# Three weighted sums of a GRU step: normalised inside the sum, or multiplied first and normalised after

## The chip, the cores and the metric

The kernel runs on one core of one Trainium2 chip. The metric is device time in microseconds (us). The kernel before takes 4612.37 us, the median of 3 runs from 4610.79 to 4615.42.

## The reference, cut to what matters

The model has four pairs of blocks over x of shape (2, 512, 128). Only the first block is touched: a GRU over 512 steps for 2 sequences, which at every step attends over 77 context words.

```python
def step(h, x_t):                       # h (2, 128), enc_hiddens (2, 77, 128)
    combined = concatenate([broadcast(h), enc_hiddens], axis=2)
    score = tanh(einsum('bsk,kh->bsh', combined, W_att))
    score = einsum('bsh,h->bs', score, V_att[:, 0])
    attn = softmax(score, axis=-1)
    context = einsum('bs,bsh->bh', attn, enc_hiddens)
    inp = concatenate([x_t, context], axis=1)
    gz, gr, gh = split(inp @ Wi + b, 3, axis=1)
    rz, rr, rh = split(h @ Uh, 3, axis=1)
    z = sigmoid(gz + rz); r = sigmoid(gr + rr)
    hh = tanh(gh + r * rh)
    return z * h + (1 - z) * hh
```

The other blocks (mixtures of experts, attention, a slot attention) come after it and depend on its output.

## The kernel before, in words

The 128 hidden features lie on the 128 partitions, so h of one sequence is one column. A unit is one step of one sequence: 512 steps by 2 sequences make 1024 units, and unit n works for sequence n mod 2. The two sequences don't depend on each other, but all units run in one fixed order on every engine; nothing is scheduled at run time. Engines wait for each other through semaphores.

What does not depend on h is computed ahead: `gx` (x times its part of Wi, with the bias) and `encw` (the context words times their part of Wi, three gates by 77 words). So `context @ Wi` becomes, for each gate, a sum over 77 words of attention weight times `encw`. A sigmoid is computed as a tanh of half its argument: r is (1 + tanh)/2, and `uh_h` holds half of the candidate's Uh.

One unit:

- TensorE waits for h (`h_ready`), adds h's part to the attention argument (line 255), computes h times Uh for the candidate and r (257, 258), waits for tanh, computes the scores on all partitions at once (261), then h times Uh for z (262, which signals `u_ps`), the next context part (247) and one matmul on zeros (267) that nobody reads.
- ScalarE, in this order: tanh of unit n (275), the two gates of unit n-1 (279), the candidate of unit n-1 (283), exp of unit n with the sum over words as accumulator `total` (288). So the exp of a unit stands behind the candidate of the unit before it.
- VectorE, per unit: the reciprocal of `total` (315), a copy of the candidate's recurrent product (316), three custom reductions (297) for r, z and the candidate, each of which sums `encw` times `expo` over 77 words with `inv` as scale and `rec` as start value and reads its accumulator out into `pre`. Then, once the gates are there, two one-column operations for the new h (324, 326), half of the next unit's h (303), the new h itself (333, waits for the candidate), and `rec` of the next unit (308: recurrent product plus `gx`).

In the trace a VectorE operation with an accumulator is two instructions: the operation and the reading of the accumulator. Names in the rows carry a number ahead (I-190hist is the tile `hist`, the history of h). After the change the numbers shift by one or so: I-206pre becomes I-205pre.

Of the kernel before, what the change touches and what calls it, by code (L numbers as in the profile page):

```python
# [16 lines left out]
P = 128  # L17
# [3 lines left out]
S = 77  # L21
# [163 lines left out]
def recurrence(nc, k, small, nT, hist):  # L185
# [9 lines left out]
    with ExitStack() as ctx:  # L195
# [3 lines left out]
        uh_h = sbuf(ctx, nc, "uh_h", [P, P])  # L199
        tanh_s = sbuf(ctx, nc, "tanh_s", [P, B, S])  # L200
        expo = sbuf(ctx, nc, "expo", [P, B, S])
        junk = sbuf(ctx, nc, "junk", [P, 8, S])
        v2 = {n: sbuf(ctx, nc, n, [P, B]) for n in "total inv rh hh half zc zh".split()}
        total, inv, rh, hh, half, zc, zh = v2.values()
        rec, pre = (sbuf(ctx, nc, n, [P, B, 3]) for n in ("rec", "pre"))
# [33 lines left out]
        with stage(nc, "h_ready att_ps tanh_done scores exp_done u_ps inv_done rec rh_done half_done "  # L239
                       "pre_gates pre_h gates_done hh_done zc_done zh_done") as (block, s):  # L240
            units = [(t, b) for t in range(T) for b in range(B)]
            NU = len(units)

# [25 lines left out]
            @block.scalar  # L269
            def _(e):  # L270
                for n in range(NU + 1):
                    if n < NU:
                        t, b = units[n]
                        e.wait_ge(s.att_ps, n + 1)
                        e.activation(tanh_s[:, b, :], att[b][:, 0:S], ACT.Tanh).then_inc(s.tanh_done, 1)  # L275
                    if n:
                        t, b = units[n - 1]
                        e.wait_ge(s.pre_gates, 2 * n)
                        e.activation(gate_t[:, b, :], pre[:, b, Z:H], ACT.Tanh, scale=0.5).then_inc(s.gates_done, 1)  # L279
                        e.wait_ge(s.pre_h, n)  # L280
                        e.wait_ge(s.gates_done, n)
                        e.wait_ge(s.rh_done, n)
                        e.activation(hh[:, b:b + 1], gate_t[:, b, R:R + 1], ACT.Tanh, scale=rh[:, b:b + 1],  # L283
                                     bias=pre[:, b, H:H + 1]).then_inc(s.hh_done, 1)
                    if n < NU:
                        t, b = units[n]
                        e.wait_ge(s.scores, n + 1)
                        e.activation(expo[:, b, :], sco[b][:, 0:S], ACT.Exp,
                                     accum_out=total[:, b:b + 1]).then_inc(s.exp_done, 1)

            @block.vector
            def _(e):
                for b in range(B):
                    e.tensor_copy(hist[:, b:b + 1, 0], g_("h0")[:, b:b + 1]).then_inc(s.h_ready, 1)

                def gate(g, b):
                    return e.tensor_tensor_reduce(junk[:, 2 * g + b, :], encw[:, g, b, :], expo[:, b, :],  # L297
                                                  inv[:, b:b + 1], rec[:, b, g:g + 1], ALU.mult, ALU.add,
                                                  pre[:, b, g:g + 1])

                def halve(n):
                    t, b = units[n]
                    e.tensor_scalar(half[:, b:b + 1], hist[:, b:b + 1, t], 0.5, None, ALU.mult).then_inc(s.half_done, 1)
# [6 lines left out]
                e.wait_ge(s.h_ready, 1)  # L310
                halve(0)
                recurrent_part(0)
                for n, (t, b) in enumerate(units):
                    e.wait_ge(s.exp_done, n + 1)
                    e.reciprocal(inv[:, b:b + 1], total[:, b:b + 1]).then_inc(s.inv_done, 1)
                    e.tensor_copy(rh[:, b:b + 1], rec_ps[b][:, H * wide:H * wide + 1]).then_inc(s.rh_done, 1)
                    e.wait_ge(s.inv_done, n + 1)
                    e.wait_ge(s.rec, n + 1)
                    gate(R, b).then_inc(s.pre_gates, 1)
                    gate(Z, b).then_inc(s.pre_gates, 1)  # L320
                    gate(H, b).then_inc(s.pre_h, 1)
                    e.wait_ge(s.gates_done, n + 1)
                    e.wait_ge(s.half_done, n + 1)
                    e.scalar_tensor_tensor(zh[:, b:b + 1], gate_t[:, b, Z:Z + 1], 1.0, half[:, b:b + 1], ALU.add,
                                           ALU.mult).then_inc(s.zh_done, 1)
                    e.tensor_scalar(zc[:, b:b + 1], gate_t[:, b, Z:Z + 1], -0.5, 0.5, ALU.mult, ALU.add).then_inc(s.zc_done, 1)
                    if n + 1 < NU:
                        e.wait_ge(s.h_ready, n + 2)
                        halve(n + 1)
                    e.wait_ge(s.hh_done, n + 1)  # L330
                    e.wait_ge(s.zc_done, n + 1)
                    e.wait_ge(s.zh_done, n + 1)
                    e.scalar_tensor_tensor(hist[:, b:b + 1, t + 1], hh[:, b:b + 1], zc[:, b:b + 1], zh[:, b:b + 1],  # L333
                                           ALU.mult, ALU.add).then_inc(s.h_ready, 1)
                    if n + 1 < NU:
                        recurrent_part(n + 1)

# [2566 lines left out]
```

## Time and profile before

| | |
|---|---|
| median of the runs | 4612.37 us |
| span of the profiled execution | 4611.5 us |
| stretch of the recurrence in it | about 31 to 1900 us |
| one unit in it | 1.82 us |
| VectorE busy in that stretch | 1668.78 of 1869.00 us |
| ScalarE busy in that stretch | 1060.39 of 1869.00 us |
| granted TensorE clock in that stretch | 1.00 (2.4 GHz) |

The profiled execution has a span (from its first to its last instruction) and no separate time of its own here; the span lies 0.9 us under the median of the runs, so either can stand for the other. The page's chain that ended last stops after the last block and doesn't reach into the recurrence. There one unit repeats 1024 times with hardly any change, so a timeline of one unit tells more than any share of the span.

### The profile page before, as it was taken

Reading aid. Unit: us, or ns where it says so; the run is one execution under the profiler, and the core shown is the slowest. Engines: PE = TensorE matmul, PEld = TensorE weight load, DVE = VectorE, ACT = ScalarE, POOL = GpSimd, SP = SyncE. Lnnn points to the kernel's source line nnn. Section 1 sums busy time; section 2 is a strip of 40 time slices with the busy share of each in tenths; the row PEclk is TensorE's granted clock in tenths of the full one; section 3 lists DMA queues with packets and bytes.
Section 4 is the critical chain, followed back from the end, with each engine's and each line's share of the span. In section 5 each row is a group of like instructions: output and inputs, shape, how many; then the busy total and the mean of one; then the engine's idle time right before and its main releaser. Section 6 shows DMA issues by size and latency. Waiting matters only on the chain. (4 is left out here: it accounts for less than half of the span.)

```text
span 4611.5 us, 83547 instructions
## 1 busy us (share of the span) xinstructions
PE 4031.0 (87%) x24597; PEld 2622.9 (57%) x24597; DVE 3249.7 (70%) x16939; ACT 2277.7 (49%) x7483; POOL 407.0 (9%) x338
## 2 busy tenths in 40 slices
PE   8999999999999999876888888888887346979897
PEld 6888888888888888653333333333333223644456
DVE  7888888888888888665666666666664455456543
ACT  5555555555555555432655555555555222236432
POOL 0000000000000000011111111111111010024310
PEclk9999999999999999886988888888888667989998
DMA  0000000000000000012122222222220002500001
GB/s 30 2 2 2 2 2 2 2 2 2 2 2 2 2 2 2 15 43 69 27 50 54 50 54 50 54 50 54 49 51 17 5 4 72 139 30 6 11 10 42
DMA packets 92091, 121.98 MB, mean 26 GB/s; under 512 B 28292, under 2 KB 75583, under 8 KB 91396
## 3 DMA queue, kind: packets, MB, share of 16 engines
q1 hardware_dynamic: 91651, 116.82, 10.0%
q8 instruction: 191, 3.13, 0.3%
q14 instruction: 249, 2.03, 0.1%
HBM read 85.42 MB, written 30.53 MB: 25 GB/s over the span
## 5 line engine op out<-in xcount | busy, mean ns | idle before, releaser
L297 DVE CUSTOM_DVE_ANT_0 I-197junk<-I-193encw,I-196expo,I-205rec 128x77 f32<-128x77 f32 x3072 | 945.6, 356 | 7.0
L1335 DVE TENSOR_REDUCE I-41263nmax<-ps 128x1 f32<-128x512 f32 x768 | 500.9, 686 | 201.8 <-PE ps L1003 192.0
L1223 ACT ACTIVATE I-41266prob<-ps 128x512 f32<-128x512 f32 x768 | 428.4, 595 | 238.1 <-PE ps L1040 235.5
L275 ACT ACTIVATE I-195tanh_s<-ps 128x77 f32<-128x77 f32 x1024 | 241.3, 236 | 594.9 <-PE ps L255 594.9
L255 PEld LDWEIGHTS ps<-I-190hist,I-49small 128*128 128x128 f32 x2048 | 304.6, 188 | 298.3 <-DVE I-190hist L333 298.3
L255 PE MATMUL ps<-I-190hist,I-49small 128*128 128x77 f32 x2048 | 456.4, 304 | 0.2
L261 PE MATMUL ps<-I-195tanh_s,I-49small 128*128 128x77 f32 x2048 | 454.6, 304 | 0.0
L262 PE MATMUL ps<-I-190hist,I-49small 128*128 128x128 f32 x2048 | 439.5, 296 | 0.0
L257 PE MATMUL ps<-I-190hist,I-194uh_h 128*128 128x128 f32 x2048 | 439.5, 296 | 0.0
L283 ACT ACTIVATE I-201hh<-I-207gate_t,I-206pre,I-200rh 128x1 f32<-128x1 f32 x1024 | 395.5, 386 | 88.0 <-DVE I-206pre L297 0.2
L1003 PE MATMUL ps<-I-41257kS,I-41256qS 96*128 96x512 bf16 x768 | 346.2, 470 | 83.0 <-DVE I-41263nmax L1335 58.0
L258 PE MATMUL ps<-I-190hist,I-49small 128*128 128x128 f32 x2048 | 393.9, 273 | 0.0
L267 PE MATMUL ps<-I-191zeros 128*128 128x512 bf16 x1024 | 388.1, 379 | 0.0
L333 DVE SCALAR_TENSOR_TENSOR I-190hist<-I-201hh,I-203zc,I-204zh 128x1 f32<-128x1 f32 x1024 | 225.2, 220 | 193.3 <-ACT I-201hh L283 193.3
L247 PE MATMUL ps<-I-49small 128*128 128x77 f32 x2048 | 350.7, 253 | 1.4 <-PEq L73 1.4
L261 PEld LDWEIGHTS ps<-I-195tanh_s,I-49small 128*128 128x128 f32 x2048 | 304.6, 188 | 27.7
L247 PEld LDWEIGHTS ps<-I-49small 128*128 128x128 f32 x2048 | 310.7, 192 | 1.6 <-issue 1.6
L257 PEld LDWEIGHTS ps<-I-190hist,I-194uh_h 128*128 128x128 f32 x2048 | 311.0, 192 | 0.0
L262 PEld LDWEIGHTS ps<-I-190hist,I-49small 128*128 128x128 f32 x2048 | 310.9, 192 | 0.0
L258 PEld LDWEIGHTS ps<-I-190hist,I-49small 128*128 128x128 f32 x2048 | 310.8, 192 | 0.0
L1040 PE MATMUL ps<-I-41256qS,I-41257kS 128*128 128x512 bf16 x768 | 277.9, 399 | 34.7 <-ACT I-41266prob L1223 23.9
L279 ACT ACTIVATE I-207gate_t<-I-206pre 128x2 f32<-128x2 f32 x1024 | 209.3, 204 | 127.3 <-DVE I-206pre L297 1.1
(542 smaller groups left out, 7062.9 us busy)
## 6 DMA issues: line engine op xcount, KB each, us to landing
I-41256qS<-parts SPq DMA_DIRECT2D x96, 192.0 KB, 4.9
parts<-I-41275room SPq DMA_DIRECT2D x36, 384.0 KB, 2.5
parts<-I-41275room SPq DMA_DIRECT2D x36, 256.0 KB, 2.1
I-41257kS<-parts SPq DMA_DIRECT2D x48, 192.0 KB, 4.6
I-61029spread<-gates_rows SPq DMA_DIRECT2D x24, 256.0 KB, 4.1
I-61030spread<-gates_rows SPq DMA_DIRECT2D x22, 256.0 KB, 4.1
I-61031spread<-gates_rows SPq DMA_DIRECT2D x22, 256.0 KB, 4.0
parts<-I-41275room SPq DMA_DIRECT2D x36, 128.0 KB, 1.8
```

The lines of the kernel that those rows point to most:

```text
L247: e.matmul(att[b][:, 0:S], w_e, encT[:, b * S:(b + 1) * S], start=True, stop=False)
L255: e.matmul(att[b][:, 0:S], w_h, now.to_broadcast([P, S]), start=False, stop=True).then_inc(s.att_ps, 1)
L257: e.matmul(row[:, H * wide:(H + 1) * wide], uh_h[:], now, start=True, stop=True, skip_group_check=True)
L258: e.matmul(row[:, R * wide:(R + 1) * wide], uh[:, R * P:(R + 1) * P], now, start=True, stop=True, skip_group_check=True)
L261: e.matmul(sco[b][:, 0:S], v_rep, tanh_s[:, b, :], start=True, stop=True).then_inc(s.scores, 1)
L262: e.matmul(row[:, Z * wide:(Z + 1) * wide], uh[:, Z * P:(Z + 1) * P], now, start=True, stop=True, skip_group_check=True).then_inc(s.u_ps, 1)
L267: e.matmul(k.ps[:, 7, :], zeros[:, 0:P], zeros[:], start=True, stop=True)
L283: e.activation(hh[:, b:b + 1], gate_t[:, b, R:R + 1], ACT.Tanh, scale=rh[:, b:b + 1], bias=pre[:, b, H:H + 1]).then_inc(s.hh_done, 1)
L297: return e.tensor_tensor_reduce(junk[:, 2 * g + b, :], encw[:, g, b, :], expo[:, b, :], inv[:, b:b + 1], rec[:, b, g:g + 1], ALU.mult, ALU ...
L1003: e.matmul(k.ps[:, b, :], qS[0:ROWS_QK, c, 4 * m + j, i * P:(i + 1) * P], kS[0:ROWS_QK, c, 4 * m + j, :], start=True, stop=True, skip_grou ...
L1223: e.activation(prob[:, tau % 2, j, :], k.ps[:, b, :], ACT.Exp, scale=scale).then_inc(free[b], 1)
L1335: e.tensor_reduce(nmax[:, U % HG, i, j:j + 1], k.ps[:, use[0], :], AX.X, ALU.max, negate=True).then_inc(free[use[0]], 1)
```

## The change

The custom reductions go. In their place VectorE issues a multiply of `encw` and `expo` with a sum over the words as accumulator (`weigh`, an ordinary SCALAR_TENSOR_TENSOR with the immediate 1.0), unscaled and without a start value, and then a short operation that multiplies the sums by `inv` and adds `rec`: one for r and z together (two columns), one for the candidate. The candidate's argument, `gate_t * recurrent product + pre`, which ScalarE formed through its scale and bias operands, is formed by VectorE into `arg`. The halving of h and the copy into `rh` go; `kept` = (zc - 1) * h takes the place of `zh`. `rec` moves from behind the new h of the unit before to behind the reciprocal of its own unit. TensorE's program is as before.

```diff
                     if n:
                         t, b = units[n - 1]
-                        e.wait_ge(s.pre_gates, 2 * n)
+                        e.wait_ge(s.pre_gates, n)
                         e.activation(gate_t[:, b, :], pre[:, b, Z:H], ACT.Tanh, scale=0.5).then_inc(s.gates_done, 1)
-                        e.wait_ge(s.pre_h, n)
-                        e.wait_ge(s.gates_done, n)
-                        e.wait_ge(s.rh_done, n)
-                        e.activation(hh[:, b:b + 1], gate_t[:, b, R:R + 1], ACT.Tanh, scale=rh[:, b:b + 1],
-                                     bias=pre[:, b, H:H + 1]).then_inc(s.hh_done, 1)
+                        e.wait_ge(s.arg_done, n)
+                        e.activation(hh[:, b:b + 1], arg[:, b:b + 1], ACT.Tanh).then_inc(s.hh_done, 1)
...
-                def gate(g, b):
-                    return e.tensor_tensor_reduce(junk[:, 2 * g + b, :], encw[:, g, b, :], expo[:, b, :],
-                                                  inv[:, b:b + 1], rec[:, b, g:g + 1], ALU.mult, ALU.add,
-                                                  pre[:, b, g:g + 1])
...
+                def finish(n):
+                    t, b = units[n]
+                    e.wait_ge(s.gates_done, n + 1)
+                    e.tensor_scalar(zc[:, b:b + 1], gate_t[:, b, Z:Z + 1], -0.5, 0.5, ALU.mult, ALU.add).then_inc(s.zc_done, 1)
+                    e.wait_ge(s.pre_h, n + 1)
+                    e.scalar_tensor_tensor(arg[:, b:b + 1], gate_t[:, b, R:R + 1], rec_ps[b][:, H * wide:H * wide + 1],
+                                           pre[:, b, H:H + 1], ALU.mult, ALU.add).then_inc(s.arg_done, 1)
+                    e.wait_ge(s.zc_done, n + 1)
+                    e.scalar_tensor_tensor(kept[:, b:b + 1], zc[:, b:b + 1], 1.0, hist[:, b:b + 1, t], ALU.subtract,
+                                           ALU.mult).then_inc(s.kept_done, 1)
+                    e.wait_ge(s.hh_done, n + 1)
+                    e.wait_ge(s.kept_done, n + 1)
+                    e.scalar_tensor_tensor(hist[:, b:b + 1, t + 1], hh[:, b:b + 1], zc[:, b:b + 1], kept[:, b:b + 1],
+                                           ALU.mult, ALU.subtract).then_inc(s.h_ready, 1)
+
+                def weigh(g, b):
+                    e.scalar_tensor_tensor(prod[:, b, g, :], encw[:, g, b, :], 1.0, expo[:, b, :], ALU.mult, ALU.mult,
+                                           accum_out=sums[:, b, g:g + 1]).then_inc(s.sums, 1)
...
                     e.wait_ge(s.exp_done, n + 1)
-                    e.reciprocal(inv[:, b:b + 1], total[:, b:b + 1]).then_inc(s.inv_done, 1)
-                    e.tensor_copy(rh[:, b:b + 1], rec_ps[b][:, H * wide:H * wide + 1]).then_inc(s.rh_done, 1)
+                    weigh(R, b)
+                    weigh(Z, b)
+                    invert(n)
+                    recurrent_part(n)
                     e.wait_ge(s.inv_done, n + 1)
                     e.wait_ge(s.rec, n + 1)
-                    gate(R, b).then_inc(s.pre_gates, 1)
-                    gate(Z, b).then_inc(s.pre_gates, 1)
-                    gate(H, b).then_inc(s.pre_h, 1)
...
+                    e.wait_ge(s.sums, 3 * n + 2)
+                    e.scalar_tensor_tensor(pre[:, b, Z:H], sums[:, b, Z:H], inv[:, b:b + 1], rec[:, b, Z:H], ALU.mult,
+                                           ALU.add).then_inc(s.pre_gates, 1)
+                    weigh(H, b)
+                    e.wait_ge(s.sums, 3 * n + 3)
+                    e.scalar_tensor_tensor(pre[:, b, H:H + 1], sums[:, b, H:H + 1], inv[:, b:b + 1], rec[:, b, H:H + 1],
+                                           ALU.mult, ALU.add).then_inc(s.pre_h, 1)
+                    finish(n)
```

VectorE's order for one unit in the middle of the recurrence, before, with the semaphores that each instruction waits for (ISA is the custom reduction, or the reading of its accumulator):

```order
L315 RECIPROCAL I-199inv<-I-198total 128x1 [waits I-264exp_done]
L316 COPY I-200rh<-ps 128x1
L297 ISA I-197junk,I-206pre<-I-193encw,I-196expo,I-205rec,I-199inv 128x77 [waits I-267rec,I-266inv_done]
L297 ISA I-206pre 128x1
...
L324 SCALAR_TENSOR_TENSOR I-204zh<-I-207gate_t,I-202half 128x1 [waits I-269half_done,I-272gates_done]
L326 TENSOR_SCALAR I-203zc<-I-207gate_t 128x1
L303 TENSOR_SCALAR I-202half<-I-190hist 128x1 [waits I-260h_ready]
L333 SCALAR_TENSOR_TENSOR I-190hist<-I-201hh,I-203zc,I-204zh 128x1 [waits I-275zh_done,I-274zc_done,I-273hh_done]
L308 TENSOR_TENSOR I-205rec<-ps,I-192gx 128x3 [waits I-265u_ps]
```

The same unit's VectorE order in the changed kernel, from the first product to the new h (line numbers are those of the changed kernel):

```order
L318 SCALAR_TENSOR_TENSOR I-197prod,I-206sums<-I-193encw,I-196expo 128x77 [waits I-264exp_done]
L318 SCALAR_TENSOR_TENSOR I-197prod,I-206sums<-I-193encw,I-196expo 128x77
L300 RECIPROCAL I-199inv<-I-198total 128x1
L296 TENSOR_TENSOR I-204rec<-ps,I-192gx 128x3 [waits I-265u_ps]
L330 SCALAR_TENSOR_TENSOR I-205pre<-I-206sums,I-199inv,I-204rec 128x2 [waits I-268sums,I-267rec,I-266inv_done]
L318 SCALAR_TENSOR_TENSOR I-197prod,I-206sums<-I-193encw,I-196expo 128x77
L334 SCALAR_TENSOR_TENSOR I-205pre<-I-206sums,I-199inv,I-204rec 128x1 [waits I-268sums]
L305 TENSOR_SCALAR I-202zc<-I-207gate_t 128x1 [waits I-271gates_done]
L307 SCALAR_TENSOR_TENSOR I-200arg<-I-207gate_t,ps,I-205pre 128x1 [waits I-270pre_h]
L310 SCALAR_TENSOR_TENSOR I-203kept<-I-202zc,I-190hist 128x1 [waits I-274zc_done]
L314 SCALAR_TENSOR_TENSOR I-190hist<-I-201hh,I-202zc,I-203kept 128x1 [waits I-275kept_done,I-273hh_done]
```

`rec` (L308 before) now stands between the reciprocal and the first `pre`, and three operations that wait for a VectorE result (L330, L334, L307) stand where the custom reductions followed each other with no wait between them. The accumulators of L318 are read by instructions that this list doesn't show.

ScalarE's order around the candidate, before:

```order
L279 ACTIVATE I-207gate_t<-I-206pre 128x2 [waits I-270pre_gates]
L283 ACTIVATE I-201hh<-I-207gate_t,I-206pre,I-200rh 128x1 [waits I-268rh_done,I-272gates_done,I-271pre_h]
L288 ACTIVATE I-196expo,I-198total<-ps 128x77 [waits I-263scores]
L275 ACTIVATE I-195tanh_s<-ps 128x77 [waits I-261att_ps]
```

and in the changed kernel:

```order
L279 ACTIVATE I-207gate_t<-I-205pre 128x2 [waits I-269pre_gates]
L281 ACTIVATE I-201hh<-I-200arg 128x1 [waits I-272arg_done]
L285 ACTIVATE I-196expo,I-198total<-ps 128x77 [waits I-263scores]
L275 ACTIVATE I-195tanh_s<-ps 128x77 [waits I-261att_ps]
```

The order is the same; the candidate reads one tile in place of three and waits for VectorE's `arg`, and the exp of the next unit still stands behind it.

## Rows read from the trace of the kernel before

**Rows 1.** Stretch of the recurrence: us, busy us by engine, granted clock (PEclk), DMA.
```profile
core 0: us, PE busy (x) PEld busy (x) DVE busy (x) ACT busy (x) POOL busy (x), PEclk, DMA share, GB/s
31.00:1900.00 1869.00, 1866.74 (x13283) 1540.79 (x13282) 1668.78 (x13299) 1060.39 (x5114) 0.00 (x0) 1.00 0.01 2
```

**Rows 2.** Groups by line, 100 to 1800 us: busy us, mean ns, idle before, its releaser.
```profile
L297 DVE CUSTOM_DVE_ANT_0 I-197junk<-I-193encw,I-196expo,I-205rec 128x77 f32<-128x77 f32 x2793 | 859.7, 356 | 6.3
...
L255 PEld LDWEIGHTS ps<-I-190hist,I-49small 128*128 128x128 f32 x1862 | 276.8, 188 | 271.3 <-DVE I-190hist L333 271.3
...
L275 ACT ACTIVATE I-195tanh_s<-ps 128x77 f32<-128x77 f32 x931 | 219.4, 236 | 540.3 <-PE ps L255 540.3
L333 DVE SCALAR_TENSOR_TENSOR I-190hist<-I-201hh,I-203zc,I-204zh 128x1 f32<-128x1 f32 x931 | 204.7, 220 | 175.6 <-ACT I-201hh L283 175.6
```

**Rows 3.** Timeline of VectorE, one unit: start us, duration us, instruction.
```profile
1003.01 0.16 DVE L315 RECIPROCAL I-199inv<-I-198total 128x1 f32<-128x1 f32 x1
1003.09 0.14 DVE L316 COPY I-200rh<-ps 128x1 f32<-128x1 f32 x1
1003.24 0.36 DVE L297 CUSTOM_DVE_ANT_0 I-197junk<-I-193encw,I-196expo,I-205rec 128x77 f32<-128x77 f32 x1
1003.52 0.08 DVE L297 DVE_READ_ACCUMULATOR2_ANT I-206pre<- 128x1 f32 x1
1003.52 0.36 DVE L297 CUSTOM_DVE_ANT_0 I-197junk<-I-193encw,I-196expo,I-205rec 128x77 f32<-128x77 f32 x1
...
1004.08 0.09 DVE L297 DVE_READ_ACCUMULATOR2_ANT I-206pre<- 128x1 f32 x1
1004.15 0.16 DVE L324 SCALAR_TENSOR_TENSOR I-204zh<-I-207gate_t,I-202half 128x1 f32<-128x1 f32 x1
...
1004.29 0.14 DVE L303 TENSOR_SCALAR I-202half<-I-190hist 128x1 f32<-128x1 f32 x1
1004.62 0.22 DVE L333 SCALAR_TENSOR_TENSOR I-190hist<-I-201hh,I-203zc,I-204zh 128x1 f32<-128x1 f32 x1 [0.18 <-ACT I-201hh L283]
1004.76 0.15 DVE L308 TENSOR_TENSOR I-205rec<-ps,I-192gx 128x3 f32<-128x3 f32 x1
1004.83 0.16 DVE L315 RECIPROCAL I-199inv<-I-198total 128x1 f32<-128x1 f32 x1
```

**Rows 4.** Timeline of ScalarE, the same unit's gates and candidate, the next unit's exp.
```profile
1003.92 0.20 ACT L279 ACTIVATE I-207gate_t<-I-206pre 128x2 f32<-128x2 f32 x1
1004.20 0.39 ACT L283 ACTIVATE I-201hh<-I-207gate_t,I-206pre,I-200rh 128x1 f32<-128x1 f32 x1
1004.50 0.21 ACT L288 ACTIVATE I-196expo<-ps 128x77 f32<-128x77 f32 x1
1004.61 0.19 ACT L288 ACTIVATION_READ_ACCUMULATOR I-196expo<-ps 128x1 f32 x1
```

**Rows 5.** Timeline of TensorE: attention argument and scores, two passes each.
```profile
1003.07 0.45 PE L255 MATMUL ps<-I-190hist,I-49small 128*128 128x77 f32 x2
...
1003.85 0.44 PE L261 MATMUL ps<-I-195tanh_s,I-49small 128*128 128x77 f32 x2
```

**Rows 6.** Timeline of VectorE elsewhere: two products of 77 columns behind each other.
```profile
2328.83 0.23 DVE L1404 TENSOR_TENSOR I-41275room<-ps,I-49small 128x77 f32<-128x77 f32 x1
2328.98 0.23 DVE L1406 TENSOR_TENSOR I-41275room<-ps,I-49small 128x77 f32<-128x77 f32 x1
```

**Rows 7.** Groups by shape, VectorE: two, one and no scalar read per partition.
```profile
L114 DVE TENSOR_SCALAR I-55xh<-I-51x,I-57mv,I-59rstd 128x128 f32<-128x128 f32 x48 | 13.4, 342 | 0.8
...
L1802 DVE TENSOR_SCALAR I-59574xr<-I-59574xr,I-59583sc 128x128 f32<-128x128 f32 x8 | 1.7, 281 | 0.0
...
L1805 DVE TENSOR_SCALAR I-59575xq<-I-59574xr 128x128 bf16<-128x128 f32 x8 | 1.2, 221 | 0.0
```

**Rows 8.** Timeline of VectorE elsewhere: an operation that waits for the one before it.
```profile
4404.97 0.80 DVE L2407 TENSOR_REDUCE I-65823total<-I-65824prob 128x8 f32<-128x616 f32 x1 [0.18 <-ACT I-65824prob L2374]
4405.80 0.20 DVE L2409 RECIPROCAL I-65823total<-I-65823total 128x8 f32<-128x8 f32 x1
```

**Rows 9.** Groups by shape, VectorE: a wide product with both operands in SBUF.
```profile
L1372 DVE TENSOR_TENSOR I-41267o<-I-41267o,I-41268wide 128x512 f32<-128x512 f32 x36 | 24.9, 692 | 13.6 <-POOL I-41267o L1525 11.2
```

More of the change, by code:

```diff
@@ L201, in recurrence @@
         expo = sbuf(ctx, nc, "expo", [P, B, S])
[L202 to L205, printed above, removed]
+        prod = sbuf(ctx, nc, "prod", [P, B, 3, S])
+        v2 = {n: sbuf(ctx, nc, n, [P, B]) for n in "total inv arg hh zc kept".split()}
+        total, inv, arg, hh, zc, kept = v2.values()
+        rec, pre, sums = (sbuf(ctx, nc, n, [P, B, 3]) for n in ("rec", "pre", "sums"))
         gate_t = sbuf(ctx, nc, "gate_t", [P, B, 2])
@@ L237, in _ @@
                 e.activation(encw[:].rearrange("p g b s -> p (g b s)"), k.ps[:, 6, 0:3 * B * S], ACT.Copy).then_inc(s.kept, 1)
-        with stage(nc, "h_ready att_ps tanh_done scores exp_done u_ps inv_done rec rh_done half_done "
-                       "pre_gates pre_h gates_done hh_done zc_done zh_done") as (block, s):
+        with stage(nc, "h_ready att_ps tanh_done scores exp_done u_ps inv_done rec sums "
+                       "pre_gates pre_h gates_done arg_done hh_done zc_done kept_done") as (block, s):
             units = [(t, b) for t in range(T) for b in range(B)]
@@ L294, in _ @@
                     e.tensor_copy(hist[:, b:b + 1, 0], g_("h0")[:, b:b + 1]).then_inc(s.h_ready, 1)
-                def gate(g, b):
-                    return e.tensor_tensor_reduce(junk[:, 2 * g + b, :], encw[:, g, b, :], expo[:, b, :],
-                                                  inv[:, b:b + 1], rec[:, b, g:g + 1], ALU.mult, ALU.add,
-                                                  pre[:, b, g:g + 1])
-                def halve(n):
-                    t, b = units[n]
-                    e.tensor_scalar(half[:, b:b + 1], hist[:, b:b + 1, t], 0.5, None, ALU.mult).then_inc(s.half_done, 1)
                 def recurrent_part(n):
@@ L308, in recurrent_part, with invert @@
                     e.tensor_tensor(rec[:, b, :], rec_ps[b][:, 0:3 * wide:wide], gx[:, t, :, b], ALU.add).then_inc(s.rec, 1)
-                e.wait_ge(s.h_ready, 1)
-                halve(0)
-                recurrent_part(0)
+                def invert(n):
+                    t, b = units[n]
+                    e.reciprocal(inv[:, b:b + 1], total[:, b:b + 1]).then_inc(s.inv_done, 1)
+                def finish(n):
+                    t, b = units[n]
+                    e.wait_ge(s.gates_done, n + 1)
[10 more added lines that the diff above has]
+                                           ALU.mult, ALU.subtract).then_inc(s.h_ready, 1)
@@ L317, in _ @@
                     e.wait_ge(s.inv_done, n + 1)
                     e.wait_ge(s.rec, n + 1)
-                    gate(R, b).then_inc(s.pre_gates, 1)
-                    gate(Z, b).then_inc(s.pre_gates, 1)
-                    gate(H, b).then_inc(s.pre_h, 1)
[L322 to L334, printed above, removed]
@@ L335, in _ @@
-                    if n + 1 < NU:
-                        recurrent_part(n + 1)
+                    e.wait_ge(s.sums, 3 * n + 2)
[5 more added lines that the diff above has]
+                                           ALU.mult, ALU.add).then_inc(s.pre_h, 1)
```

## The prediction

> **What bounds the kernel now.** I read the stretches first: the recurrence takes 1869 of the span's 4611.5 us, VectorE is busy for 1668.78 of them, and the granted TensorE clock is 1.00 (2.4 GHz) throughout [rows 1]. Then the groups by line of this stretch, for who waits: TensorE's weight load waits for the new h (271.3 us in 931 units), ScalarE's tanh for TensorE (540.3), and VectorE's new h for the candidate (175.6) [rows 2]. Every engine waits a little, so no engine's busy share settles it; the loop has to be followed through one unit.
>
> In the timelines the reciprocal starts at 1003.01 and again at 1004.83 [rows 3]: 1.82 us for a unit. From the reciprocal to the first custom reduction is 0.23 us, three follow at a step of 0.28, and the third's accumulator is read by 1004.17. The candidate starts at 1004.20, which is 1.19 after the reciprocal [rows 3, 4]. From there two ways lead to the next reciprocal. By ScalarE: the exp of the next unit starts 0.30 after the candidate, its accumulator is read 0.11 later for 0.19, and 0.03 after that the reciprocal starts. By VectorE: the candidate ends at 1004.59, h starts at 1004.62, `rec` at 1004.76, and the reciprocal at 1004.83. Both give 1.19 + 0.63 = 1.82: two ends of equal length, and the way from the exp to the candidate belongs to both.
>
> TensorE is not on it. From the start of a unit's h (1004.62 less one period is 1002.80) to the end of the scores (1003.85 + 0.44, and some 0.04 to be seen) are 1.53 us [rows 5]; the exp starts at 1004.50, 0.17 later.
>
> **The change part by part.** I count from the moment the exp of a unit is seen by VectorE; durations end with the semaphore, while the next instruction that waits for nothing starts a step after the start.
>
> *Products.* A product of 77 columns has a step of 0.15 us [rows 6]. It reads one operand from PSUM and is the plain form; a one-column scalar-tensor-tensor takes 0.16 (L324) where the three-column sum L308 takes 0.15 [rows 3], so I take 0.16 for `weigh`. The custom reduction agrees: each scalar read per partition costs 60 ns (221, 281, 342 for none, one, two) [rows 7], and 0.28 less two of them is 0.16. Its accumulator's reading adds nothing to the step: the next custom starts in the same moment, at 1003.52. The ends for `weigh`'s step: 0.15 as the plain product, 0.28 as the custom (nothing gained). I take 0.16, to which two rows lead.
>
> *To the gates.* r at 0, z at 0.16, reciprocal at 0.32, `rec` 0.08 later (as the copy behind the reciprocal) at 0.40, ending at 0.55. `rec` was hidden: at 1004.76 it lay beside the reading of the exp's accumulator. Now it is on the path. The first `pre` waits for three semaphores. One wait costs 0.03 (4405.77 to 4405.80) [rows 8]; the custom, which waits for two, started 0.07 after the reciprocal's end (1003.17 to 1003.24). I take 0.07, bounds 0.03 and 0.10. So `pre` starts at 0.62. Behind it in VectorE's queue stand the candidate's product and everything up to h, and ScalarE's gates wait for it.
>
> *To the candidate's argument.* `pre` has a scalar per partition, as L333 has (0.22 long, next start after 0.14). The third product starts at 0.76; its sum is read from 0.92 for 0.09, to 1.01. After a wait of 0.03 the candidate's `pre` runs from 1.04 to 1.26, after another `arg` from 1.29 to 1.51, both 0.22. `arg` takes its scalar from PSUM; the copy L316 from PSUM (0.14) is no longer than L303 from SBUF (0.14), so I add nothing. The candidate starts at 1.54, against 1.19 before. The gates' tanh is no obstacle: from 0.62 + 0.22 + 0.03 it runs 0.20, to 1.07, and `zc` fits in ahead of `arg`.
>
> *ScalarE.* Without scale and bias tiles the candidate should take what the gates take, 0.20 in place of 0.39. L283's successor starts 0.09 before its end, so the exp follows 0.11 after the candidate's start, not 0.30: a gain of 0.19. Exp at 1.65, accumulator read from 1.76 to 1.95, seen at 1.98.
>
> *What costs or brings nothing.* The halving (1004.29) and `zh` lay beside the candidate's tanh, ahead of the wait at 1004.62; their going frees nothing. The copy into `rh` was on the path, 0.08, and is inside the 1.19. `kept` starts behind `arg` at 1.43 and ends at 1.59, while h waits for the candidate until 1.54 + 0.20 + 0.03 = 1.77; without that cover it would cost its 0.16. h's own way: 1.77 + 0.14 = 1.91, now 0.07 short of the exp's, so the exp alone closes the loop.
>
> *Sum.* A unit takes 1.98 in place of 1.82 us: the sums get cheaper and ScalarE returns 0.19, but `rec`, two normalisations and `arg`, each behind a wait, come onto the path. 1024 x 0.16 = 164 us. From the span, 4611.5 + 164 = 4775 us, and the median of the runs is within 1 us of that span. TensorE still has room: h's start to scores 1.53, exp to its sight 0.33, and on to the next h 1.77 make 3.63 for the two periods that one sequence has, that is 1.82 a unit.
>
> *A rule against this change.* The wide product from SBUF shows full rate: 512 columns in 692 ns against some 230 for 77 is about 1.06 ns a column [rows 6, 9]. The Trainium skill ("Vector Engine (DVE) Microarchitecture Reference", section 7, "Points that are easy to get wrong") says that a scalar-tensor-tensor with two non-bf16 sources in SBUF runs at half throughput, since both read ports are taken. `weigh` is of that kind; the trace of before shows no wide operation of just that form, so the rule stands untested here. By the rows the sum is 4775, by the rule about the 5021 of the first rival below.
>
> **The rivals.**
>
> *Products at two cycles a column, or an accumulator that takes a slot.* 77 columns cost 0.08 more than three (0.15 against the 0.07 from `rec` to the reciprocal), so half rate adds 0.08 to each product; a reading that holds the engine for its 0.08 adds the same. Three on the path: +0.24, 2.22 us a unit, 4611.5 + 1024 x 0.40 = 5021 us. For it: the custom's 0.28 would also come out if its start value were not charged as a scalar. Against it: the product of rows 9, and the custom's reading, which took no slot.
>
> *A waiting operation fetches its scalar for nothing (the other side).* If the 60 ns for a scalar were paid while the operation waits at its semaphore, both `pre` and `arg` would take 0.16 and start their followers 0.06 sooner: 3 x 0.06 = 0.18, 1.80 us a unit, 4611.5 - 20 = 4591 us. It decides from 0.16 saved on. Against it: L333 waits 0.18 us for the candidate and is still 0.22 long.
>
> *TensorE's clock falls.* A longer unit leaves TensorE waiting longer. At 1.2 GHz the two pairs of matmuls in rows 5 take 0.89 more, and the 3.63 of two periods becomes 4.52: 2.26 a unit, 5062 us. Against it: the clock stayed at 1.00 although the weight load waits 0.29 us in each unit (271.3 over 931) [rows 1, 2].
>
> **How the numbers follow.** The forecast has 0.67; the first rival 0.17, the second 0.07, the clock 0.05; 0.04 lies elsewhere, mostly slower. The forecast's own range comes from a product's step of 0.15 and a wait of 0.03 (1.91 us, 4704) up to a wait of 0.10 and 0.02 of rounding in a sum of some fifteen terms (2.03 us, 4827). The whole range reaches from 4700 over the first rival, to 5030. About 0.2%, some 9 us, is what a measurement of this kernel can tell from no change. Faster gets 0.05 from the second rival, the same 0.03 from its weaker forms, slower the rest, 0.92.
>
> **What would show it.** In a timeline of one unit after: r to z at 0.16 or 0.24 us; the first `pre` 0.07 after `rec`'s end; `pre` and `arg` 0.22 long or 0.16; the candidate 0.20 long; the exp starting 0.11 behind it; h waiting for the candidate; a unit of 1.98; granted clock 1.00. I am wrong if a product with its reading has another step, if a wait for VectorE's own result costs less than 0.03, or if TensorE's scores, not the candidate, release the exp.

## The result: 4.55% slower

The changed kernel takes 4821.86 us (median of 4 runs, 4818.32 to 4825.58) against 4612.51 for the kernel before beside it; the ratio is 1.0455, 95% interval 1.044 to 1.047. The profiled spans are 4816.5 and 4611.5 us. The median lies 209 us above before, where 164 were forecast: the time is inside the forecast's own range (to 4827), 47 us above its centre.

The stretches of the changed kernel, the recurrence and what follows it (us, then the busy us of TensorE, its weight load, VectorE, ScalarE and GpSimd, the granted clock, DMA share, GB/s), answer to [rows 1]:

```profile
31.00:2105.00 2074.00, 1864.11 (x13021) 1539.87 (x13275) 1722.81 (x14297) 875.49 (x5106) 0.00 (x0) 1.00 0.01 1
2105.00:4816.00 2711.00, 2135.73 (x11173) 1075.62 (x11281) 1579.26 (x3639) 1210.26 (x2365) 405.22 (x331) 0.85 0.17 43
```

The whole difference lies in the recurrence: the new h of the first and of the last of its units started at 30.9 and 1899.6 us before and start at 32.9 and 2110.6 now, so 1868.7 us became 2077.7, 209.0 more. (The two profiled spans differ by 205.0 only: the first h comes 1.9 later, and what follows the last one takes 6.0 less in the changed kernel's profile. The runs of one kernel differ by 5 to 7 us among themselves.) The clock stays at 1.00 in it, its level of 2.4 GHz. VectorE is busy 54 us longer, ScalarE 185 us shorter: with every engine idle a part of each unit, the busy shares again settle nothing.

The groups by line of the changed kernel, 100 to 1800 us (busy us, mean ns | idle us before, its releaser), answer to [rows 2]:

```profile
L318 DVE SCALAR_TENSOR_TENSOR I-197prod<-I-193encw,I-196expo 128x77 f32<-128x77 f32 x2511 | 527.0, 235 | 0.0
L318 DVE DVE_READ_ACCUMULATOR I-197prod<-I-193encw,I-196expo 128x1 f32 x2511 | 206.3, 82 | 6.2
...
L330 DVE SCALAR_TENSOR_TENSOR I-205pre<-I-206sums,I-199inv,I-204rec 128x2 f32<-128x2 f32 x837 | 185.5, 222 | 84.3
...
L314 DVE SCALAR_TENSOR_TENSOR I-190hist<-I-201hh,I-202zc,I-203kept 128x1 f32<-128x1 f32 x838 | 183.3, 219 | 167.6 <-ACT I-201hh L281 167.6
```

The product of 77 columns takes 235 ns where the custom reduction took 356. The first `pre` (L330) has idle time ahead of it, 84.3 us in 837 units or 0.10 each. A unit still got longer, so what counts is the distance between starts along the unit, not the duration of one operation. One unit of the changed kernel on VectorE (start us, duration us), which answers to [rows 3]:

```profile
1001.95 0.24 DVE L318 SCALAR_TENSOR_TENSOR I-197prod<-I-193encw,I-196expo 128x77 f32<-128x77 f32 x1
1002.12 0.08 DVE L318 DVE_READ_ACCUMULATOR I-197prod<-I-193encw,I-196expo 128x1 f32 x1
1002.12 0.24 DVE L318 SCALAR_TENSOR_TENSOR I-197prod<-I-193encw,I-196expo 128x77 f32<-128x77 f32 x1
...
1002.27 0.16 DVE L300 RECIPROCAL I-199inv<-I-198total 128x1 f32<-128x1 f32 x1
1002.35 0.14 DVE L296 TENSOR_TENSOR I-204rec<-ps,I-192gx 128x3 f32<-128x3 f32 x1
1002.59 0.22 DVE L330 SCALAR_TENSOR_TENSOR I-205pre<-I-206sums,I-199inv,I-204rec 128x2 f32<-128x2 f32 x1
1002.73 0.23 DVE L318 SCALAR_TENSOR_TENSOR I-197prod<-I-193encw,I-196expo 128x77 f32<-128x77 f32 x1
1002.89 0.08 DVE L318 DVE_READ_ACCUMULATOR I-197prod<-I-193encw,I-196expo 128x1 f32 x1
1003.01 0.22 DVE L334 SCALAR_TENSOR_TENSOR I-205pre<-I-206sums,I-199inv,I-204rec 128x1 f32<-128x1 f32 x1
...
1003.26 0.22 DVE L307 SCALAR_TENSOR_TENSOR I-200arg<-I-207gate_t,ps,I-205pre 128x1 f32<-128x1 f32 x1
1003.40 0.15 DVE L310 SCALAR_TENSOR_TENSOR I-203kept<-I-202zc,I-190hist 128x1 f32<-128x1 f32 x1
1003.75 0.22 DVE L314 SCALAR_TENSOR_TENSOR I-190hist<-I-201hh,I-202zc,I-203kept 128x1 f32<-128x1 f32 x1 [0.20 <-ACT I-201hh L281]
1003.97 0.24 DVE L318 SCALAR_TENSOR_TENSOR I-197prod<-I-193encw,I-196expo 128x77 f32<-128x77 f32 x1
```

And the same unit's candidate and the next unit's exp on ScalarE, which answer to [rows 4]:

```profile
1003.52 0.20 ACT L281 ACTIVATE I-201hh<-I-200arg 128x1 f32<-128x1 f32 x1 [0.47 <-DVE I-200arg L307]
1003.63 0.22 ACT L285 ACTIVATE I-196expo<-ps 128x77 f32<-128x77 f32 x1
1003.74 0.19 ACT L285 ACTIVATION_READ_ACCUMULATOR I-196expo<-ps 128x1 f32 x1
```

From product to product is 1003.97 - 1001.95 = 2.02 us. Between starts of h the median is 2.014 us in the changed kernel and 1.823 before: +0.191, in the 1023 intervals 195 us. The mean of the changed kernel, 2.031, lies above its median (before: 1.827 and 1.823), since every eighth unit is long. The third product of such a unit and the reading of its accumulator, on VectorE of the changed kernel, two times:

```profile
1008.77 0.23 DVE L318 SCALAR_TENSOR_TENSOR I-197prod<-I-193encw,I-196expo 128x77 f32<-128x77 f32 x1
1009.06 0.08 DVE L318 DVE_READ_ACCUMULATOR I-197prod<-I-193encw,I-196expo 128x1 f32 x1
...
1025.03 0.23 DVE L318 SCALAR_TENSOR_TENSOR I-197prod<-I-193encw,I-196expo 128x77 f32<-128x77 f32 x1
1025.31 0.08 DVE L318 DVE_READ_ACCUMULATOR I-197prod<-I-193encw,I-196expo 128x1 f32 x1
```

The reading starts 0.29 and 0.28 after its product, where the unit at 1002.73 has 0.16, and the two places lie 16.26 us apart, eight units. What of these delays lies behind the product's end is the 6.2 us of idle time in the second row of the groups. Summed over the recurrence, the units exceed their median by 17.4 us here (0.2 of it in the first unit) and by 3.7 before. So 195 + 13.7 = 209 us, the whole difference of the loop.

### The profile page after: what moved, and what is told of

The parts are those of the page before. It is cut to its first block and busy times, and to the rows that moved or that the text cites. A ratio compares the mean times of both kernels' runs of the same rounds, so it can differ in the third digit from the quotient of the medians.

```text
span 4816.5 us, 82159 instructions
## 1 busy us (share of the span) xinstructions
PE 4013.5 (83%) x24233; PEld 2623.1 (54%) x24597; DVE 3307.3 (69%) x17963; ACT 2095.6 (44%) x7483; POOL 407.6 (8%) x338
## 5 line engine op out<-in xcount | busy, mean ns | idle before, releaser
L318 DVE SCALAR_TENSOR_TENSOR I-197prod<-I-193encw,I-196expo 128x77 f32<-128x77 f32 x3072 | 644.8, 235 | 1.8 <-ACT I-196expo L285 1.8
L281 ACT ACTIVATE I-201hh<-I-200arg 128x1 f32<-128x1 f32 x1024 | 207.6, 203 | 493.8 <-DVE I-200arg L307 493.8
L314 DVE SCALAR_TENSOR_TENSOR I-190hist<-I-201hh,I-202zc,I-203kept 128x1 f32<-128x1 f32 x1024 | 224.0, 219 | 204.8 <-ACT I-201hh L281 204.8
L330 DVE SCALAR_TENSOR_TENSOR I-205pre<-I-206sums,I-199inv,I-204rec 128x2 f32<-128x2 f32 x1024 | 227.0, 222 | 103.1
L267 PE MATMUL ps<-I-191zeros 128*128 128x512 bf16 x768 | 291.1, 379 | 0.0
L1040 PE MATMUL ps<-I-41256qS,I-41257kS 128*128 128x512 bf16 x671 | 244.7, 396 | 38.6 <-ACT I-41266prob L1223 24.4
```

The costliest lines, as they stand in the source:

```text
L267: e.matmul(k.ps[:, 7, :], zeros[:, 0:P], zeros[:], start=True, stop=True)
L318: e.scalar_tensor_tensor(prod[:, b, g, :], encw[:, g, b, :], 1.0, expo[:, b, :], ALU.mult, ALU.mult, accum_out=sums[:, b, g:g + 1]).then_i ...
L1040: e.matmul(k.ps[:, b, :], kS[0:ROWS_ALL, c, 4 * n + j, x * P:(x + 1) * P], qS[0:ROWS_ALL, c, 4 * n + j, :], start=True, stop=True, skip_gr ...
```

## The experiments

Two families: four kernels change one thing in the changed kernel, two put one part of the change into the kernel before. Then four combine what was found. All were timed beside the kernel before; times are medians, ratios are to the kernel before, with 95% intervals.

### The candidate's argument back on ScalarE

```diff
-                        e.wait_ge(s.arg_done, n)
-                        e.activation(hh[:, b:b + 1], arg[:, b:b + 1], ACT.Tanh).then_inc(s.hh_done, 1)
+                        e.activation(hh[:, b:b + 1], gate_t[:, b, R:R + 1], ACT.Tanh, scale=rh[:, b:b + 1],
+                                     bias=pre[:, b, H:H + 1]).then_inc(s.hh_done, 1)
...
                     weigh(H, b)
+                    e.tensor_copy(rh[:, b:b + 1], rec_ps[b][:, H * wide:H * wide + 1]).then_inc(s.rh_done, 1)
```

> The changed kernel with one part undone: the candidate's argument is formed by ScalarE again (scale and bias operands, with the copy of the recurrent product beside the third product). Theory (the loop exp, products, gates, candidate, exp): VectorE's 0.22 us and its wait (0.03) go, but the candidate is 0.39 us long again and lets the exp follow only after 0.29, not 0.11, so a unit gets shorter by some 0.25 - 0.18 = 0.07 us: 75 us less than the changed kernel, about 4747 us. Rival (the argument on VectorE is the whole loss, as ScalarE's idle time of 494 us ahead of the candidate suggests): at least 200 us less, 4620 us or below.

Measured: 4748.26 us, 1.0289 (1.0272 to 1.0306), 74 us under the changed kernel. Moving `arg` to VectorE therefore lost, although it made the candidate 0.19 shorter. ScalarE in this kernel:

```profile
1001.00 0.39 ACT L283 ACTIVATE I-201hh<-I-207gate_t,I-205pre,I-200rh 128x1 f32<-128x1 f32 x1 [0.21 <-DVE I-205pre L335]
1001.30 0.21 ACT L288 ACTIVATE I-196expo<-ps 128x77 f32<-128x77 f32 x1
```

The exp is 0.30 behind the candidate, not 0.11; but the candidate is released by `pre` itself, and `arg` with its wait is gone from the path. The unit is 1.940. The rival, that `arg` is the whole loss, fell.

### `rec` ahead of the exp, as before

```diff
+                recurrent_part(0)
                 for n, (t, b) in enumerate(units):
...
                     invert(n)
-                    recurrent_part(n)
...
                     finish(n)
+                    if n + 1 < NU:
+                        recurrent_part(n + 1)
```

> The changed kernel with rec of the next unit computed behind the new h again. Theory: rec and the wait for its end leave the path; the first pre then waits for the reciprocal, and starts about 0.51 us after the first product's start, not 0.64: a unit of 1.89 us in place of 2.01, about 130 us less than the changed kernel, 4692 us. Rival (rec is hidden wherever it stands, the loss lies in the two added normalising operations alone): 4822 us as the changed kernel.

Measured: 4731.76 us, 1.0257 (1.024 to 1.0274): 90 us less, a unit of 1.926 against the 1.89 expected. VectorE from the reciprocal to the first `pre`:

```profile
1000.29 0.16 DVE L300 RECIPROCAL I-199inv<-I-198total 128x1 f32<-128x1 f32 x1
1000.52 0.22 DVE L330 SCALAR_TENSOR_TENSOR I-205pre<-I-206sums,I-199inv,I-204rec 128x2 f32<-128x2 f32 x1
```

The rival, that `rec` was hidden, fell. The size fell short by 0.04: `pre` starts 0.07 after the reciprocal's end (1000.45), not 0.03, with two more semaphores still waited for.

### The same waits in another order

```diff
                     recurrent_part(n)
-                    e.wait_ge(s.inv_done, n + 1)
                     e.wait_ge(s.rec, n + 1)
+                    e.wait_ge(s.inv_done, n + 1)
                     e.wait_ge(s.sums, 3 * n + 2)
```

> The changed kernel with nothing changed but the order in which the first pre names its three semaphores: rec first. Theory (the wait on the instruction itself is passed 0.03 us after rec's end, the others stand in a separate wait ahead of it that holds up VectorE's sequencer and adds some 0.07 us; so the term for this wait, taken as 0.07 and measured as 0.10, depends on which semaphore comes last in which place): pre starts 0.03 us after rec's end, a unit is 0.065 us shorter, about 4755 us. Rival (three semaphores cost what they cost in any order): 4822 us.

Measured: 4768.06 us, 1.0334 (1.0316 to 1.0351). Nothing but the order of two waits has changed, and 54 us are gone. VectorE from `rec` to `pre`, and the separate wait ahead of `pre`, by the groups of its line (durations in ns, least, median and most):

```profile
1001.37 0.14 DVE L296 TENSOR_TENSOR I-204rec<-ps,I-192gx 128x3 f32<-128x3 f32 x1
1001.55 0.22 DVE L330 SCALAR_TENSOR_TENSOR I-205pre<-I-206sums,I-199inv,I-204rec 128x2 f32<-128x2 f32 x1
...
L329 DVEq EVENT_SEMAPHORE  x861: 81/82/83, 100.7 to 1799.3; - x173
```

The same line of the changed kernel:

```profile
L329 DVEq EVENT_SEMAPHORE  x837: 140/141/144, 100.7 to 1798.5; - x168
```

`pre` has three semaphores to wait for. One wait sits on the instruction; the others are an instruction of their own ahead of it (EVENT_SEMAPHORE, on VectorE's sequencer, DVEq). With the reciprocal named first, `rec`, which comes last, fell into the separate one, which then lasted 141 ns, and `pre` started 0.10 after `rec`'s end (1002.49 to 1002.59). With `rec` named first the separate one lasts 82 ns, and `pre` starts 0.04 after `rec`'s end (1001.51). The difference of 0.06 is the 0.055 by which the unit shrank, from 2.014 to 1.959.

### Eleven memsets ahead of the loop

```diff
+                for j in range(11):
+                    e.memset(pad[:, j:j + 1], 0.0)
                 for n, (t, b) in enumerate(units):
```

> The changed kernel with eleven one-column memsets of an unused tile on VectorE ahead of the recurrence's loop, and nothing else. Every eighth unit of the changed kernel is 0.134 us longer, always between the third product and the reading of its accumulator; VectorE issues 16 instructions a unit, so this is every 128th instruction. Theory (a stall of the instruction stream at every 128th instruction, which falls on the path after the change): eleven more instructions move it to the wait for the candidate, where it is hidden; 17 us less, about 4805 us. Rival (something in that unit's work or another engine's): the long units stay, 4822 us.

Measured: 4811.70 us, 1.0427 (1.041 to 1.0445). Eleven instructions more, 10 us less. The accumulator's readings in its groups, 100 to 1800 us:

```profile
L319 DVE DVE_READ_ACCUMULATOR I-197prod<-I-193encw,I-196expo 128x1 f32 x2529 | 208.3, 82 | 0.0
```

The 6.2 us of idle time ahead of these readings are 0.0, and not one long unit is left; the mean unit falls from 2.031 to 2.017, while the median (+0.003) stays. In the profiled loop that is 14.7 us. VectorE issues 16 instructions a unit (eleven operations, three readings of an accumulator, two separate waits), so every eighth unit means every 128th instruction. What is shown is that the place in the instruction stream decides, and that a stall put elsewhere in the unit costs nothing. Why the stream stalls there is argued only. From the DMA queues on the page of the changed kernel (packets, MB, share):

```profile
q14 instruction: 240, 1.97, 0.1%
```

These are packets of 8.2 KB, and in the recurrence a series of them comes every 16.25 us, eight units apart (116.13, 132.38, 148.63). From 100 to 1700 us each long reading is followed by the start of such a packet 0.64 to 0.96 us later; so the two go together, but a packet that starts afterwards isn't what that reading waited for. The Trainium skill ("Runtime: NRT & Kernel Launch", "Instruction fetch mechanics") has instructions refilled in blocks of 256, mostly hidden. The trace has a period of 128 instructions, and the stall is hidden or not by what stands at that place.

### `arg` on VectorE alone, in the kernel before

```diff
                     e.wait_ge(s.gates_done, n + 1)
+                    e.wait_ge(s.pre_h, n + 1)
+                    e.scalar_tensor_tensor(arg[:, b:b + 1], gate_t[:, b, R:R + 1], rec_ps[b][:, H * wide:H * wide + 1],
+                                           pre[:, b, H:H + 1], ALU.mult, ALU.add).then_inc(s.arg_done, 1)
```

ScalarE's candidate reads `arg`, and the copy into `rh` is gone.

> The kernel before with one part of the change alone: the candidate's argument on VectorE, right behind the gates, and no copy of the recurrent product. Theory: arg is reached through a wait for the third reduction's sum (0.10 us in a separate wait), takes 0.22 us, and ScalarE starts the candidate 0.25 to 0.32 us later than before, while the exp follows 0.18 sooner behind it and the reductions start up to 0.03 sooner without the copy: 0.07 to 0.13 us a unit, 4680 to 4750 us. Rival (the shorter candidate pays for the argument): 4612 us or less.

Measured: 4752.28 us, 1.0301 (1.0283 to 1.0318), just over the 4750 us at which the expectation ended; a unit of 1.962. VectorE's first custom reduction, and its way from the third sum to `arg`:

```profile
999.97 0.16 DVE L312 RECIPROCAL I-199inv<-I-198total 128x1 f32<-128x1 f32 x1
1000.19 0.36 DVE L294 CUSTOM_DVE_ANT_0 I-197junk<-I-193encw,I-196expo,I-205rec 128x77 f32<-128x77 f32 x1
...
1001.04 0.08 DVE L294 DVE_READ_ACCUMULATOR2_ANT I-206pre<- 128x1 f32 x1
1001.22 0.23 DVE L320 SCALAR_TENSOR_TENSOR I-200arg<-I-207gate_t,ps,I-206pre 128x1 f32<-128x1 f32 x1
```

`arg` starts 0.10 after the sum is there (1001.12), again a separate wait, and the candidate behind it. With custom reductions and without, `arg` on VectorE costs: 139 us here, 74 us in the first experiment. The first reduction starts 0.22 after the reciprocal though no copy stands between them; with the copy it was 0.23 [rows 3].

### No halving alone, in the kernel before

```diff
-                    e.scalar_tensor_tensor(zh[:, b:b + 1], gate_t[:, b, Z:Z + 1], 1.0, half[:, b:b + 1], ALU.add,
-                                           ALU.mult).then_inc(s.zh_done, 1)
...
-                        halve(n + 1)
...
+                    e.scalar_tensor_tensor(kept[:, b:b + 1], zc[:, b:b + 1], 1.0, hist[:, b:b + 1, t], ALU.subtract,
+                                           ALU.mult).then_inc(s.kept_done, 1)
```

> The kernel before with the halving of h gone and kept = (zc - 1) * h in place of zh. Theory: these operations lie beside the candidate's tanh, so nothing changes: 4612 us, within 0.3%. Rival (VectorE's busy time is what bounds): one operation of 0.06 to 0.08 us less in each unit, 4530 to 4550 us.

Measured: 4626.16 us (8 runs), 1.0029 (1.0019 to 1.004). The median unit is 1.823, the same as before to the nanosecond, so the removal itself frees nothing, and the rival, a gain of 60 us and more, fell. The 13 us that it loses come from long units: it issues 15 instructions a unit, the 128th wanders through the unit, and the units' excess over their median is 17.9 us against 3.7. Counted along its stream, 79 of the 83 starts that come over 0.04 us late (60 to 1700 us) are the same 128th instruction or the one behind it, so the period doesn't depend on 16 instructions a unit.

### Everything off the path

The plain products stay; `rec` goes back behind h, the reciprocal goes first, three products follow, and the candidate has its scale and bias again. Two waits are also named in another order: `sums` first for the first `pre`, `gates_done` first for the candidate.

```diff
+                    invert(n)
                     weigh(R, b)
                     weigh(Z, b)
-                    invert(n)
-                    recurrent_part(n)
+                    weigh(H, b)
+                    e.wait_ge(s.sums, 3 * n + 2)
                     e.wait_ge(s.inv_done, n + 1)
                     e.wait_ge(s.rec, n + 1)
-                    e.wait_ge(s.sums, 3 * n + 2)
```

> The plain products kept, but rec behind the new h again, all three products ahead of the first pre, the candidate's argument on ScalarE again, and the wait that comes last named first (sums for pre, gates_done for the candidate). Theory, from the steps measured after the change: reciprocal 0.08, three products to 0.56, pre to 0.78, gates from 0.82 to 1.02, candidate at 1.06, exp at 1.35, seen at 1.69 us: 1.69 to 1.70 us a unit, 0.12 to 0.13 under the kernel before, 4480 to 4500 us. Rival (the plain products bring nothing and the added normalising costs its time wherever it stands): at least as long as the kernel before, 4612 us. TensorE's way of two periods would allow 1.67.

Measured: 4500.85 us, 0.9758 (0.9742 to 0.9774): 113 us under the kernel before, 321 under the changed one. VectorE and ScalarE of this kernel:

```profile
1000.10 0.17 DVE L303 RECIPROCAL I-199inv<-I-198total 128x1 f32<-128x1 f32 x1
1000.64 0.22 DVE L331 SCALAR_TENSOR_TENSOR I-205pre<-I-206sums,I-199inv,I-204rec 128x2 f32<-128x2 f32 x1
...
1000.91 0.15 DVE L336 COPY I-200rh<-ps 128x1 f32<-128x1 f32 x1
...
1000.90 0.20 ACT L279 ACTIVATE I-207gate_t<-I-205pre 128x2 f32<-128x2 f32 x1
1001.18 0.39 ACT L283 ACTIVATE I-201hh<-I-207gate_t,I-205pre,I-200rh 128x1 f32<-128x1 f32 x1
1001.47 0.22 ACT L288 ACTIVATE I-196expo<-ps 128x77 f32<-128x77 f32 x1
```

The candidate starts 1.08 after VectorE's first operation of the unit, where it was 1.19 before and 1.57 in the changed kernel (1001.95 to 1003.52); a unit is 1.705. Nearly all of the gain over the kernel before lies ahead of the gates: they start 0.80 after the reciprocal, where it was 0.91 [rows 3, 4]. The candidate is held by its separate wait for the copy, which ends at 1001.06, 0.12 earlier, though the gates end later (1001.10); the last experiment, which moves the copy, shows it. So the plain products pay as soon as the normalisation isn't a second chain behind them. What the other order of the two waits brings by itself was not tried; the candidate follows the gates by 0.08 both here and before.

### The same with `arg` on VectorE

The diff is against the combined kernel. ScalarE's candidate reads `arg` alone, and the copy is gone.

```diff
                     e.wait_ge(s.gates_done, n + 1)
+                    e.wait_ge(s.pre_h, n + 1)
+                    e.scalar_tensor_tensor(arg[:, b:b + 1], gate_t[:, b, R:R + 1], rec_ps[b][:, H * wide:H * wide + 1],
+                                           pre[:, b, H:H + 1], ALU.mult, ALU.add).then_inc(s.arg_done, 1)
                     e.tensor_scalar(zc[:, b:b + 1], gate_t[:, b, Z:Z + 1], -0.5, 0.5, ALU.mult, ALU.add).then_inc(s.zc_done, 1)
```

> The version called combined, with the candidate's argument on VectorE as in the change. Theory: arg from 1.05 to 1.28 us, candidate at 1.31, exp 0.11 later at 1.42, seen at 1.76: 0.06 to 0.07 us a unit more than combined, some 4550 us. Rival (in this order VectorE has time to spare, so that arg costs nothing): as combined, 4480 to 4500 us.

Measured: 4620.85 us (10 runs), 1.0014 (1.0005 to 1.0024): 70 us over the expectation, which missed. VectorE and the candidate:

```profile
1000.61 0.23 DVE L306 SCALAR_TENSOR_TENSOR I-200arg<-I-207gate_t,ps,I-205pre 128x1 f32<-128x1 f32 x1
1000.75 0.15 DVE L308 TENSOR_SCALAR I-202zc<-I-207gate_t 128x1 f32<-128x1 f32 x1
1000.93 0.16 DVE L310 SCALAR_TENSOR_TENSOR I-203kept<-I-202zc,I-190hist 128x1 f32<-128x1 f32 x1
1001.20 0.22 DVE L314 SCALAR_TENSOR_TENSOR I-190hist<-I-201hh,I-202zc,I-203kept 128x1 f32<-128x1 f32 x1
...
1000.87 0.20 ACT L281 ACTIVATE I-201hh<-I-200arg 128x1 f32<-128x1 f32 x1 [0.29 <-DVE I-200arg L306]
```

The candidate ends at 1001.07, `kept` at 1001.09, and h starts at 1001.20: with `arg` ahead of `zc` and the candidate short, `kept` has lost its cover. The kernel issues 17 instructions a unit (eleven operations, three readings, three separate waits), so the stall wanders here too, and its units exceed their median by 18.0 us. What `arg` alone costs in this order is therefore not separated here.

### The combined kernel, eleven instructions later

```diff
+                for j in range(11):
+                    e.memset(pad[:, j:j + 1], 0.0)
                 recurrent_part(0)
```

> The version called combined with eleven one-column memsets of an unused tile ahead of VectorE's loop. In combined every eighth unit is 0.08 us longer, at the first pre. Theory (the 128-instruction stall): it moves to the place ahead of the wait for the candidate and is hidden; 11 us less than combined, about 4490 us. Rival (the long units belong to the work): 4501 us.

Measured: 4493.47 us, 0.9736 (0.972 to 0.9752). The mean unit falls from 1.716 to 1.705, the long units are gone: the move of the changed kernel's stall, repeated in another kernel.

### The copy on ScalarE

```diff
+                    if n:
+                        e.wait_ge(s.rec, n)
+                        e.activation(rh[:, b:b + 1], rec_ps[b][:, H * wide:H * wide + 1], ACT.Copy).then_inc(s.rh_done, 1)
...
-                    e.tensor_copy(rh[:, b:b + 1], rec_ps[b][:, H * wide:H * wide + 1]).then_inc(s.rh_done, 1)
+                    e.memset(pad[:, 12 + b:13 + b], 0.0)
```

The diff is against the combined kernel with the eleven memsets, which stay. The new memset keeps VectorE at 16 instructions a unit.

> As combined_shifted, with the copy of the recurrent product on ScalarE, ahead of the tanh, where it waits for TensorE anyway, and a memset of an unused column in the copy's place on VectorE, so that its count stays 16. Theory: in combined the candidate waits for VectorE's copy (which ends 0.04 us before ScalarE's gates) through a separate wait, 0.08 us behind the gates; without it 0.03 to 0.05 us, so 0.03 to 0.05 us a unit less, 4445 to 4460 us, until TensorE's way (1.66 us a unit) binds. Rival (ScalarE's copy delays the tanh or the gates by as much): 4490 us or more.

Measured: 4469.86 us, 0.9684 (0.9667 to 0.97), the shortest time of this study, 3.2% under the kernel before. TensorE's scores, the gates, the candidate and the next exp on ScalarE, `kept` and h on VectorE:

```profile
1001.34 0.45 PE L262 MATMUL ps<-I-195tanh_s,I-49small 128*128 128x77 f32 x2
...
1001.30 0.20 ACT L284 ACTIVATE I-207gate_t<-I-205pre 128x2 f32<-128x2 f32 x1
1001.53 0.39 ACT L288 ACTIVATE I-201hh<-I-207gate_t,I-205pre,I-200rh 128x1 f32<-128x1 f32 x1
1001.83 0.23 ACT L293 ACTIVATE I-196expo<-ps 128x77 f32<-128x77 f32 x1
...
1001.72 0.16 DVE L315 SCALAR_TENSOR_TENSOR I-203kept<-I-202zc,I-190hist 128x1 f32<-128x1 f32 x1
1001.99 0.22 DVE L319 SCALAR_TENSOR_TENSOR I-190hist<-I-201hh,I-202zc,I-203kept 128x1 f32<-128x1 f32 x1
```

The candidate now follows the gates by 0.03 (1001.50 to 1001.53), not 0.08, and the rival fell. The unit is 1.686, not the 1.67 and less that 4445 to 4460 would need. The rows show two ends that now stand close. The exp starts 0.04 after TensorE's scores end (1001.34 + 0.45 to 1001.83), so TensorE's way, which the expectation named as the next limit, has come up to it. And h waits, in a separate wait, for `kept`, which ends at 1001.88, 0.11 earlier. Which of the two sets the unit wasn't tried.

## Why the prediction was right, and where it was short

The mechanism was right: the exp closes the loop, and the pieces that came onto the path are those that were named. One term of the sum was mis-sized, one was left out, and one reading, which no sum used, was wrong. By its own steps:

- *The loop and its end.* The exp closes the loop, as forecast: its accumulator is read by 1003.93 and the next product starts at 1003.97, while h, released by the candidate, starts 0.22 earlier and leaves VectorE 0.07 to 0.08 ahead of it.
- *Products.* Steps of 0.17 and 0.15 for R and Z, 0.16 for the third, where 0.16 was taken. The first rival, 0.24, fell: two fp32 sources of 77 columns in SBUF, with an accumulator, take 235 ns, against the 230 of the plain product in [rows 6], and the accumulator's reading takes no slot, since the next product starts in the same moment (1002.12). The Trainium skill's rule of half throughput for two non-bf16 sources in SBUF ("Vector Engine (DVE) Microarchitecture Reference", section 7, "Points that are easy to get wrong") is not borne out by this trace.
- *Scalars per partition.* `pre` and `arg` are 0.22 long, `arg` with its scalar from PSUM as well. The second rival, 0.16 while waiting, fell.
- *The candidate and the exp.* 0.20 and 0.11, as forecast.
- *The clock.* 1.00; the third rival fell.
- *What was costed at nothing.* Halving and `zh`: the median unit of their own experiment didn't move. What moved was the instruction count, which the prediction didn't consider. `kept`: covered in the changed kernel, as forecast; once its cover is gone (the two kernels above where h waits for it) it holds h. The copy into `rh`, which the prediction put on the path with 0.08, was not on it: without it the first reduction starts 0.22 after the reciprocal, with it 0.23.
- *The wait of the first `pre`: the term that was mis-sized.* Taken as 0.07 from the custom reduction's two waits, with bounds 0.03 and 0.10; it measured 0.10. Those 0.03 in 1024 units are 31 us. The row behind the 0.07 had the last event on the instruction itself; here the last event was in the separate wait. The order of the waits decided which row to take, and it can be read in the code. The experiment on that order shows it.
- *The stall at every 128th instruction: a term that was left out.* 13.7 us net; the shift by eleven instructions removed it from the loop and took 10 us off the whole time.

Together 31 + 13.7 make 45 us, as much as the loop's 209.0 exceed the 164. That they close to the microsecond is luck, as a step read to 0.01 us is 10 us in the loop. Steps after these two kept their lengths, to 0.02: `pre` to third product 0.14, its reading 0.16 later, the second `pre` 0.12 after that, `arg` 0.25 later, the candidate 0.26.

One thing isn't settled. With the last event on the instruction itself, `pre` started 0.04 after `rec`, and the operations with a single wait start 0.03 to 0.04 after what they wait for (the second `pre`, `arg`). Behind the reciprocal it was 0.07, in the custom reduction [rows 3] and with `rec` early, though the other semaphores had been met. Whether that is the reciprocal or the separate wait for the others was not taken apart.

## What to carry to other kernels

Where one unit waits for the last, replace a fused operation only if the pieces that it hid (here `rec`, the normalisation, the argument) don't come onto the path each behind a wait of its own: the cheaper product won 2.4 to 3.2% once they lay beside other work, and lost 4.5% while they didn't. Where an instruction waits for several semaphores, try to name first the one that comes last; that alone was worth 54 us here. In a loop of short units the number of instructions in a unit is a quantity to watch: compare the median with the mean of the unit, and if they differ, a shift of a few instructions shows whether the place of a stall matters.

## What the runs showed of the hardware that was not expected

- VectorE stalls at every 128th instruction of its stream: 0.13 to 0.15 us in the changed kernel, where nothing covers it (17 us in the loop), up to 0.37 at other places of the unit (the kernel without halving), and next to nothing where it stands ahead of a longer wait (3.7 us before, none after the shift). What causes it is not shown.
- From `rec`'s end to the first `pre`, both on VectorE, are 0.10 us when the wait for `rec` is a separate instruction and 0.04 when it sits on `pre`.
- Removing one instruction of a unit without any work on the path (halving) cost 13 us, by letting that stall wander.
